# A group norm folded into the weights of a 1x1 convolution, a reordered polar chain, and two stages made one

### What does this kernel compute?

```python
x = x + _L0_conv_ref(_gn(x), ...)        # layer 0: channel attention, not touched
x = x + _L1_conv_ref(_gn(x), ...)        # layer 1

def _gn(v, G=32, eps=1e-5):              # x is (8, 192, 128, 128) float32
    g = v.reshape(B_, G, C_ // G, H_, W_)
    m, s = mean(g, axis=(2, 3, 4)), var(g, axis=(2, 3, 4))
    return ((g - m) / sqrt(s + eps)).reshape(v.shape)

def _forward(x, ...):                    # of layer 1
    x1 = _c1x1(x, conv1_w)               # 192 -> 48 channels
    x_0, x_05, x_1 = x1[:, :16], x1[:, 16:32], x1[:, 32:48]
    Fre = _frft2d(x_05, 0.5)
    mag, pha = abs(Fre), angle(Fre)
    mag_out = _c1x1(_c3x3(mag * mask1, ...) * mask1 + _c1x1(mag * mask2, ...) * mask2, ...)
    pha_out = _c1x1(pha, ...)
    ifrft = abs(_frft2d(complex(mag_out * cos(pha_out), mag_out * sin(pha_out)), -0.5))
    fre = rfft2(x_1)
    mo, po = _c1x1(abs(fre), ...), _c1x1(angle(fre), ...)
    x_1o = irfft2(complex(mo * cos(po), mo * sin(po)), s=(H, W))
    x_0o = _c1x1(x_0, conv_0_w, conv_0_b)
    return _c1x1(concatenate([x_0o, ifrft, x_1o], axis=1), conv2_w)
```

### Which lines change?

The scale of the second group norm is multiplied into the weights of the first convolution once for each image, and the offset becomes a bias that a matrix product with the weights yields; the chunks of x1 go to TensorE as loaded. In the polar chain the sign part comes first, the angle of the image before is taken after all moves of the spectra, and a copy of the imaginary part stands in sq2. The inverse and the projection become one stage: the projection of image b-1 is interleaved with the inverse of image b, with 4 slots for 8 and half of the PSUM banks for each; the output is stored from GpSimd's queue and not from ScalarE's, and the root is refined in four parts.

```diff
-                pe.wait_ge(x_ready, g + 1)
-
-                for p, (w, v), done, moved in ((pX, (w0A, w0B), x0_done, x0_moved), (pY, (wA, wB), x1_done, x1_moved)):
+                pe.wait_ge(f_x[i % XS], 32 * (b * (NCH // XS) + i // XS + 1))
+
+                for p, c, done, moved in ((pX, slice(0, PAD), x0_done, x0_moved), (pY, slice(PAD, 2 * FC + PAD), x1_done, x1_moved)):
 
                     at_least(pe, moved, g - 1)
-                    for half, (wh, x) in enumerate(((w, xA), (v, xB))):
+                    for half, (wh, x) in enumerate(((sA, xA), (sB, xB))):
                         for q in range(128 // PAD):
-                            mm = pe.matmul(p[s][q * PAD:(q + 1) * PAD, 0:QP], wh[:], x[:, i % XS, q * QP:(q + 1) * QP],
+                            mm = pe.matmul(p[s][q * PAD:(q + 1) * PAD, 0:QP], wh[:, c], x[:, i % XS, q * QP:(q + 1) * QP],
                                            start=(half == 0), stop=(half == 1), skip_group_check=True)
                     mm.then_inc(done, 1)
...
+            def shift(b):
+
+                pe.wait_ge(scaled, (b + 1) * 5)
+                for n, (a, v) in enumerate(((w0A, w0B), (wA, wB))):
+                    for q in range(128 // PAD):
+                        dst = pW[q * PAD:(q + 1) * PAD, n:n + 1]
+                        pe.matmul(dst, a[:], gcur[:, 2:3], start=True, stop=False, skip_group_check=True)
+                        mm = pe.matmul(dst, v[:], gcur[0:CB, 3:4], start=False, stop=True, skip_group_check=True)
+                mm.then_inc(shifted, 1)
+
             def body(b, before):
+                shift(b)
                 for i in range(NCH):
                     chunk(b, i)
...
-            def chunk(b, i):
-                s, g = i % XS, b * NCH + i
-                act.wait_ge(f_x[s], 32 * (b * (NCH // XS) + i // XS + 1))
-                if i == 0:
-                    act.wait_ge(gset, b + 1)
-                act.activation(xA[:, s, :], xA[:, s, :], ACT.Identity, bias=gcur[:, 2:3], scale=gcur[:, 0:1])
-                act.activation(xB[:, s, :], xB[:, s, :], ACT.Identity, bias=gcur[0:CB, 3:4],
-                               scale=gcur[0:CB, 1:2]).then_inc(x_ready, 1)
+            def scale_weights(b):
+                g = gn1[:, b, :] if isinstance(b, int) else gn1[:, bass.ds(b, 1), :].rearrange("p o s -> p (o s)")
+
+                at_least(act, x1_done, b * NCH)
+                at_least(act, shifted, b)
+                act.activation(gcur[:], g, ACT.Copy).then_inc(scaled, 1)
+                act.wait_ge(scaled, b * 5 + 1)
+                for dst, w, s, c in ((sA, w0A, 0, slice(0, PAD)), (sB, w0B, 1, slice(0, PAD)),
+                                     (sA, wA, 0, slice(PAD, 2 * FC + PAD)), (sB, wB, 1, slice(PAD, 2 * FC + PAD))):
+                    k = CA if s == 0 else CB
+                    act.activation(dst[:, c], w[:], ACT.Copy, scale=gcur[0:k, s:s + 1]).then_inc(scaled, 1)
+
+            def take_offset(b):
+                act.wait_ge(shifted, b + 1)
+                at_least(act, x1_moved, b * NCH)
+                act.activation(fb[:, 0:1], pW[:, 0:1], ACT.Identity, bias=bc[:, 0:1])
+                act.activation(fb[:, 1:2], pW[:, 1:2], ACT.Copy).then_inc(offset, 1)
+                act.wait_ge(offset, b + 1)
 
             def move(b, i):
                 s, g = i % 2, b * NCH + i
                 act.wait_ge(x0_done, g + 1)
 
                 at_least(act, s1_out[s], 16 * (b * (NCH // 2) + i // 2))
-                act.activation(s1[:, s, :], pX[s][:, 0:QP], ACT.Identity, bias=bc[:, 0:1]).then_inc(x0_moved, 1)
+                act.activation(s1[:, s, :], pX[s][:, 0:QP], ACT.Identity, bias=fb[:, 0:1]).then_inc(x0_moved, 1)
                 act.wait_ge(x1_done, g + 1)
 
                 at_least(act, row_done, g - 1)
-                act.activation(s2[:, s, :], pY[s][:, 0:QP], ACT.Copy).then_inc(x1_moved, 1)
+                act.activation(s2[:, s, :], pY[s][:, 0:QP], ACT.Identity, bias=fb[:, 1:2]).then_inc(x1_moved, 1)
...
-            def move_spectra(b, before):
+            def move_spectra(b):
                 n = 0
                 for k in range(2):
                     for c in range(0, FC, 2):
@@ -1253,10 +1277,9 @@
                         act.activation(dst, pF[n % 2][:, 0:4 * FW[k]].rearrange("p (c a w) -> p c a w", c=2, a=2),
                                        ACT.Copy).then_inc(f_moved, 1)
                         n += 1
-                if before is not None:
-                    angle(before)
-
-                at_least(act, pol_v, (b - 1) * PV + 9)
+
+                at_least(act, pol_v, (b - 1) * PV + 3)
+                at_least(act, pol_a, (b - 1) * PA + 4)
                 for k in range(2):
                     for c in range(0, FC, 4):
                         for part in range(2):
@@ -1274,19 +1297,19 @@
 
             def root(b):
                 act.wait_ge(pol_v, b * PV + 1)
+                act.activation(sq2[:, 1, :], Z[:, 1, :], ACT.Copy).then_inc(pol_a, 1)
 
                 at_least(act, mp_out, b * 16 * 4 * RB)
                 act.activation(mg[:], sq2[:, 0, :], ACT.Sqrt).then_inc(pol_a, 1)
 
             def angle(b):
-                act.wait_ge(pol_v, b * PV + 7)
+                act.wait_ge(pol_v, b * PV + 11)
                 act.activation(t2[:], t2[:], ACT.Arctan).then_inc(pol_a, 1)
 
             def body(b, before):
-                chunk(b, 0)
+                scale_weights(b)
+                take_offset(b)
                 for i in range(NCH):
-                    if i + 1 < NCH:
-                        chunk(b, i + 1)
                     move(b, i)
                     if i:
                         move_turned(b, i - 1)
@@ -1295,7 +1318,9 @@
                     if before is not None and i == 2:
                         root(before)
                 move_turned(b, NCH - 1)
-                move_spectra(b, before)
+                move_spectra(b)
+                if before is not None:
+                    angle(before)
...
-                dve.wait_ge(pol_a, b * PA + 4)
+                step(dve.tensor_scalar(t2[:], Z[:, 0, :], 0.0, None, ALU.is_lt), 2)
+                step(dve.tensor_scalar(t1[:], Z[:, 1, :], 0.0, 2 * PI, ALU.is_ge, ALU.mult), 3)
                 at_least(dve, mp_out, b * 16 * 4 * RB)
-                step(dve.tensor_scalar(t1[:], mg[:], TINY, None, ALU.max), 2)
-                step(dve.reciprocal(t1[:], t1[:]), 3)
+                step(dve.scalar_tensor_tensor(out=ph[:], in0=t1[:], scalar=-PI, in1=t2[:], op0=ALU.add, op1=ALU.mult), 4)
+
+                dve.wait_ge(pol_a, b * PA + 5)
+                step(dve.tensor_scalar(t1[:], mg[:], TINY, None, ALU.max), 5)
+                step(dve.reciprocal(t1[:], t1[:]), 6)
                 step(dve.scalar_tensor_tensor(out=t1[:], in0=sq2[:, 0, :], scalar=0.5, in1=t1[:], op0=ALU.mult,
-                                              op1=ALU.mult), 4)
-                step(dve.scalar_tensor_tensor(out=mg[:], in0=mg[:], scalar=0.5, in1=t1[:], op0=ALU.mult, op1=ALU.add), 5)
-
-                step(dve.scalar_tensor_tensor(out=t1[:], in0=ab[:], scalar=TINY, in1=mg[:], op0=ALU.max, op1=ALU.add), 6)
-                dve.reciprocal(t2[:], t1[:]).then_inc(pol_r, 1)
-                dve.wait_ge(pol_r, b + 1)
-                step(dve.tensor_tensor(t2[:], Z[:, 1, :], t2[:], ALU.mult), 7)
-
-                step(dve.tensor_scalar(ab[:], Z[:, 0, :], 0.0, None, ALU.is_lt), 8)
-                step(dve.tensor_scalar(t1[:], Z[:, 1, :], 0.0, 2 * PI, ALU.is_ge, ALU.mult), 9)
-                step(dve.scalar_tensor_tensor(out=ph[:], in0=t1[:], scalar=-PI, in1=ab[:], op0=ALU.add, op1=ALU.mult), 10)
-                dve.tensor_scalar(ab[:], ab[:], -4.0, 2.0, ALU.mult, ALU.add).then_inc(pol_r2, 1)
-                dve.wait_ge(pol_r2, b + 1)
-                dve.wait_ge(pol_a, b * PA + 5)
-                step(dve.tensor_tensor(t2[:], t2[:], ab[:], ALU.mult), 11)
-                step(dve.tensor_tensor(ph[:], ph[:], t2[:], ALU.add), 12)
-
-            pol_r, pol_r2 = sem("pol_r"), sem("pol_r2")
+                                              op1=ALU.mult), 7)
+                step(dve.scalar_tensor_tensor(out=mg[:], in0=mg[:], scalar=0.5, in1=t1[:], op0=ALU.mult, op1=ALU.add), 8)
+
+                step(dve.scalar_tensor_tensor(out=t1[:], in0=ab[:], scalar=TINY, in1=mg[:], op0=ALU.max, op1=ALU.add), 9)
+                step(dve.reciprocal(t2[:], t1[:]), 10)
+                step(dve.tensor_tensor(t2[:], sq2[:, 1, :], t2[:], ALU.mult), 11)
+
+                step(dve.tensor_scalar(ab[:], ph[:], 0.0, 4.0, ALU.is_equal, ALU.mult), 12)
+                dve.wait_ge(pol_a, b * PA + 6)
+                step(dve.scalar_tensor_tensor(out=t2[:], in0=ab[:], scalar=-2.0, in1=t2[:], op0=ALU.add, op1=ALU.mult), 13)
+                step(dve.tensor_tensor(ph[:], ph[:], t2[:], ALU.add), 14)
 
             def body(b, before):
-                take_gn(b)
...
```

(249 more changed lines are left out.)

126 lines of the change are left out of this document (22 added, 104 removed).

### What does the profiler show before the change?

The page is one execution under the profiler, slowest core; times in us unless marked ns, Lnnn a source line. Parts: engine busy times, 40 slices in busy tenths (PEclk is TensorE's granted clock), DMA queues, the critical chain, the costliest instruction groups (busy, mean ns, idle before and its releaser), DMA issues. The chain is left out here.

```text
span 8652.2 us, 134672 instructions
## 1 busy us (share of the span) xinstructions
PE 7622.8 (88%) x49332; PEld 4427.6 (51%) x49332; DVE 6949.3 (80%) x6438; ACT 3743.2 (43%) x5933; POOL 436.6 (5%) x774
## 2 busy tenths in 40 slices
PE   5888999999999999999999999998888839787676
PEld 3555555555555555555555555664332314476222
DVE  6998999999899899999989989993366557433444
ACT  2444444444444444444444444443777732232000
POOL 0000000000000000000000000000112210000000
PEclk9999999999999999999999999998766669898888
DMA  4112321322222232222222222215556535565999
GB/s 110 57 49 60 90 85 60 96 86 82 73 86 86 66 90 86 75 81 86 85 72 85 86 70 68 68 56 157 141 145 162 131 82 130 117 88 77 349 355 349
DMA packets 520298, 947.22 MB, mean 109 GB/s; under 512 B 120461, under 2 KB 312382, under 8 KB 499902
## 3 DMA queue, kind: packets, MB, share of 16 engines
q1 hardware_dynamic: 446526, 666.31, 28.2%
q0 software_dynamic: 52224, 172.28, 6.9%
q10 hardware_dynamic: 20992, 101.20, 2.9%
HBM read 586.86 MB, written 285.47 MB: 101 GB/s over the span
## 5 line engine op out<-in xcount | busy, mean ns | idle before, releaser
L781 DVE SCALAR_TENSOR_TENSOR dwo<-y,wdw,dwo 128x1016 f32<-128x1016 f32 (+1 forms) x4096 | 4903.9, 1273 | 94.3 <-ACT dwo L574 94.3
L312 PE MATMUL py<-xA,wqA 128*128 128x512 f32 (+1 forms) x2720 | 1286.0, 595 | 67.6 <-ACT yn L602 27.5
L367 PEld LDWEIGHTS pV<-band,yv 128*128 128x128 f32 x9216 | 1204.4, 191 | 184.3 <-issue 134.0
L367 PE MATMUL pV<-band,yv 128*128 128x192 f32 (+2 forms) x9216 | 1238.1, 293 | 29.1 <-ACT vT L606 27.0
L564 ACT ACTIVATE y<-py 128x512 f32<-128x512 f32 (+1 forms) x1088 | 565.6, 570 | 1037.2 <-PE py L318 1037.0
L318 PE MATMUL py<-xB,wqB 64*128 64x512 f32 (+2 forms) x2720 | 762.2, 622 | 0.0
L340 PE MATMUL pS<-dwo 64*128 64x128 f32 x8192 | 581.0, 297 | 167.3 <-DVE dwo L781 167.3
L312 PEld LDWEIGHTS py<-xA,wqA 128*128 128x128 f32 x2720 | 468.1, 194 | 502.2 <-issue 398.4
L656 ACT ACTIVATE sq<-dwo 128x1024 f32<-128x1024 f32 x512 | 540.0, 1055 | 360.3 <-DVE dwo L781 186.5
L340 PEld LDWEIGHTS pS<-dwo 64*128 64x128 f32 x8192 | 532.5, 205 | 293.7 <-DVE dwo L781 256.5
L1802 PE MATMUL pp<-ct,w2s 96*128 96x512 f32 x768 | 439.9, 734 | 225.1 <-DMA pxA<-x 224.3
(11 more groups left out here) (210 smaller groups left out, 7825.1 us busy)
## 6 DMA issues: line engine op xcount, KB each, us to landing
rA<-x_in SPq DMA_DIRECT2D x138, 512.0 KB, 4.4
x<-rA SPq DMA_DIRECT2D x128, 512.0 KB, 2.9
fxA<-x SPq DMA_DIRECT2D x128, 512.0 KB, 4.1
pxA<-x SPq DMA_DIRECT2D x64, 1024.0 KB, 27.4
out<-pxA ACTq DMA_DIRECT2D x64, 1024.0 KB, 9.7
yv<-yn SPq DMA_DIRECT2D x2016, 32.0 KB, 1.9
xA<-x_in SPq DMA_DIRECT2D x112, 512.0 KB, 3.9
sA<-x_in POOLq DMA_DIRECT2D x112, 512.0 KB, 3.9
```

The source lines that it names most:

```text
L312: pe.matmul(py[m][:, 0:k * W], wqA[:, t * 128:t * 128 + 128], xA[s][:, (r0 - first) * W:(r0 - first + k) * W], start=True, stop=False)
L367: mm = pe.matmul(pV[:, at:at + part.stop - part.start], block[:, dw:dw + W], band[:, n, dw, part], start=(c == 0 and dw == 0 and part.stop ...
L781: dve.scalar_tensor_tensor(out=out, in0=y[:, t, dh:dh + R, lo + dw - 1:hi + dw - 1], scalar=wdw[:, t, 3 * dh + dw:3 * dh + dw + 1], in1=ou ...
```

### How fast was the old version?

| what | us |
|---|---|
| kernel, median of 3 runs (8652.48 to 8678.82) | 8671.41 |
| profiled execution, own time | 8653.73 |
| its span | 8652.2 |
| TensorE busy | 7622.8 (88%) |
| VectorE busy | 6949.3 (80%) |
| ScalarE busy | 3743.2 (43%) |

### What was predicted before the run?

A merged image was put near the limits of transfers (110 us) and TensorE (100 us), with order costing more; the forward chunk stage mostly at TensorE. Sum: 8,671 - 90 + 20 = about 8,600 us, range 8,480 to 8,690.

### Did it help?

Faster: a run takes 1.0% less time than it did.

| kernel | median us | runs | ratio to before, 95% interval |
|---|---|---|---|
| before | 8672.78 | 8652.48 to 8678.82 | |
| after | 8582.38 | 8563.04 to 8590.87 | 0.9897 [0.9872, 0.9922] |

What follows compares the result with a forecast made beforehand.

Steps and rivals of the forecast that it cites:

- 90 us saved by the merge: Inverse and projection: merged into one stage they were to take 970 us where they took 1,060, so 90 us saved.
- 20 us lost in the forward stage: Forward stage: expected to give nothing or to lose 20 us in all; the sum counted 20 us lost.
- How long the inverse took before: Inverse before the change: eight images about 410 us, followed by 650 us of projection, 1,060 us together.
- How long the merged stage takes: Merged stage: 120 us for each of seven images, 50 for the first inverse, 80 for the last projection, 970 us.
- 110 us of transfers for an image: Merged stage: one image needs 80 + 30 = 110 us of transfers, beside 100 us of TensorE.
- The scaling of x: Forward chunk stage: with ScalarE's scaling gone, only TensorE's idle time, 102.1 us waiting for scaled x, can come back.
- The late arctangent: Forward stage: arctangent 26 us later per image, polar stores end some 30 us into the next, TensorE stalls some 13 us.
- the new offset chain: Forward stage: the new offset chain adds about 3 us.
- Which wait carries it: Forward stage: cat0's stores wait behind the 32 polar stores, the third chunk's move for them; TensorE stalls some 13 us.

### Why the prediction came out right, and where its terms did not

The prediction said 8,600 us, from 90 us saved by the merge and 20 us lost in the forward stage. Measured were 8582.38 us from 8672.78 us. The main cause of the measured outcome is the merge of the inverse and the projection. Alone, with the old forward stage, it took the kernel from 8673.58 to 8512.08 us, 161 us less. The inverse used the DMA engines for a share of only 0.60 of its 508 us, and the projection was at 1.02 for its 643 us, so the transfers of both fill some 960 us of the 1,151; merged, with TensorE's work of both in the same time, they take 987 us. The new forward stage gives a good third of that back: alone it took the kernel to 8734.61 us, 61 us more. Both terms were too small, the gain by 71 us and the loss by 41 us. That the two errors nearly cancel, and that the forecast time came out within 20 us, is luck.

- **How long the inverse took before.** The prediction put 410 us on the eight inverse images, and 1,060 us on inverse and projection. This is the step that failed for the gain. The trace has the first spectra load at 7500.8 us and the first load of the projection at 8,009 us, so 508 us, and 1,151 us for both. The end of the mix stage had been read as 7,590 us, 90 us too late, which is an image and a half of the inverse. The first issue of the spectra loads shows that border.
- **How long the merged stage takes.** The estimate was 120 us for each of seven merged images, 130 us for the first inverse and the last projection, and 970 us in all. Measured were 118.4 us on average and 987 us, so the two ends take 158 us (987 - 7 x 118.4). The mechanism held: TensorE is busy for 94 us of an image, the DMA share is 0.97, and the loads of slots 6 and 7 stand behind the 32 spectra loads, for which TensorE waits 18.8 us in the image shown. With those loads ahead of the spectra the kernel took 8500.07 us and an image 109.4 us at a share of 1.01 to 1.02. The prediction's 110 us of transfers for an image come near to that, though its sum puts 30 us for the inverse where it had worked out 34 just before.
- **The scaling of x.** The prediction let only TensorE's idle time come back (102.1 us in all), because in most of the chunk stage TensorE was busy without gaps at 0.50 of its clock. That held: the wait for the scaled x is gone, and the clock is the same after, 0.50 in a window of ten us with TensorE busy for all of it.
- **The late arctangent.** The prediction let the arctangent, moved behind the second transforms, delay the polar stores and with them cat0's stores, so that TensorE stalls 13 us in an image; with 3 us for the new offset chain that was nearly as much as the idle time that comes back. The mechanism was right: the polar stores of an image begin 2 us behind the next image's first product, not 15 us ahead of it, cat0's stores stand behind them, ScalarE waits 16.9 us and TensorE 13.6 us. The polar stores end 23 us into the next image, where the prediction had 30. The size of the loss is the step that failed here. That one wait was foreseen, but TensorE also waits at the turnings next to it, and from the second image to the seventh these waits grew from 0.8 to 20.1 us for each image. The head of an image was sized too small as well. Between the last transform and the first chunk 10.2 us pass where 4.3 us did: 7.1 us of waiting for the scaled weights, since the arctangent with its table load (4.1 us) now lies there too, and 3.1 us of small products for the offset. The distance of two images went from 122.1 to 134.5 us. With the arctangent alone put back, the kernel took 8401.93 us, 180 us less. With it moved late in a kernel that has the merge and otherwise the old forward stage, it took 8605.64 us, 94 us more than the 8512.08 us without. So the place of one activation of 2.8 us is what the forward stage loses, and more than it: with it in its old place, fold and reordered chain make the kernel 110 us faster than the merge alone (8401.93 and 8512.08 us).
- **Which wait carries it.** The prediction named only the queue on which cat0's stores follow the polar stores. With cat0's stores on another queue the kernel took 8568.45 us against 8582.38 us, which is not clear of noise. ScalarE then waited 12.9 us at the square root that makes the magnitude, for the same polar stores, whose tile the root overwrites. The wait has two ways, and to close the one that was named is not enough.

The gains of the early arctangent and of the slots' order were measured apart from each other; a kernel with both was not tried.

The 180 us of the early arctangent are more than seven times the 20 us by which TensorE's waits for each image fall. By the traces the forward stage is 173 us shorter. Of these, 116 us lie between the first and the seventh image (six distances, 134.5 and 115.2 us). Another 41 us lie in the last distance (136.1 and 95.1 us), and 15 us in the last image's polar chain (86.0 and 71.1 us), where VectorE had waited for the polar stores of the image before. The granted clock was also high for longer in that execution, as told below, which by an estimate is worth some 40 us. How much of that follows from the missing stall and how much is chance stays open. Chance alone does not explain the gain: the slowest of that kernel's four executions took 8464.25 us, 99 us less than the fastest of the changed kernel (8563.04 us).

### What carries over to other kernels?

Work taken off an engine is first of all worth the idle time of the engine that waited for it, here 102 us for the 312 us taken off ScalarE; what else the edit moves decides the rest. Before an operation is moved to a later point in a software pipeline, follow its result to every buffer that it fills. Here a 2.8 us activation set when 32 stores began, and those held a queue and a tile that the next image needed. A stage's length is read from the first issues at its two borders, not from slices of the page: one of the two large errors here was a border 90 us off.

### What did the runs show of the hardware that was not expected?

The granted clock of TensorE in the chunk stage is 0.50, the lower of its two levels, 1.2 GHz, and it stays there through stretches in which TensorE is busy without a gap. But now and then it goes to 1.00 within such a stretch, and not in every image. Windows of the kernel with the arctangent put back, TensorE alone (us, busy and count, clock, DMA share, GB/s):

```profile
6505.00:6510.00 5.00, 4.98 (x40) 0.50 0.58 156
6510.00:6515.00 5.00, 5.00 (x42) 0.50 0.76 242
6515.00:6520.00 5.00, 5.00 (x40) 0.51 0.84 252
6520.00:6525.00 5.00, 5.00 (x72) 1.00 0.84 203
```

TensorE was busy almost without a pause from 6,500 us on in it, and did 72 products in 5 us where it had done 40 to 42. In the image before that one, 35 us of the same unbroken work (6,400 to 6,435 us) left the clock at 0.50. In windows of 5 us with at least 16 products of the chunks' first group in them, the clock was above 0.75 in 13 of 110 in the kernel before and in 8 of 115 in the kernel after. It was so in 5 of 113 with the merge alone, in 17 of 104 with the forward change alone, and in 19 of 106 with the arctangent put back. At 1.00 such a window does some 1.75 times the products (72 and 41), so by an estimate each is worth some 4 us. The same forward stage of after took 1,202 us in one trace and 1,152 us in another (6027.2 to 7179.5), and nine more such windows, some 35 us, are most of the difference. The forward stage of before took 1,093 us in its own trace and 1,116 us with the merge (6027.9 to 7144.2). That is how a single pair of traces can say 99 us where the medians say 61. What makes the clock rise in one image and not in the next, no run here tells.

When ScalarE changes from the arctangent to the copies, that costs a table load of 1.28 us in the trace, with nothing idle on either side of it. The Trainium skill, "ScalarE: Activation LUTs", section "What ACT_TABLE_LOAD costs", states about 1,283 ns for the load, with which the trace agrees. It states a drain of about 1,380 ns on top; here the measurement differs and decides. The arctangent ends at 6520.89 us, the load begins at 6520.91 us, and the next activation begins 1.29 us after that, at 6522.20 us.
